# The first residual as identity matmuls in the projection's PSUM tile, a seventh C product on VectorE, and new emission orders

## The edit

The projection's PSUM tile now begins with the residual: TensorE multiplies the identity by the loaded residual and the projection accumulates on top. `wout` is scaled by 0.25 instead of 0.5, so the tile holds half of what the norm saw before, and the norm's epsilon is divided by 4. VectorE's addition goes, and the statistics and ScalarE's normalisation read the PSUM tile, which is held until the normalisation has read it. The product of mean and inverse deviation moves from VectorE to ScalarE, as three small instructions. In the 13 groups from 2 to 14, VectorE multiplies the states by C in seven units instead of six. All order tables are new; they are left out here.

```diff
     def on_vector(g, k):
...
-        return k % 16 in (3, 9, 15)
+        return k in (3, 8, 12, 17, 21, 26, 31)
...
-        eps = sb("eps", [P, 1])
-        warm = sb("warm", [P, 1])
+        eps = sb("eps", [P, 2])
+        mv1 = sb("mv1", [P, TT, 3])
...
-            ("outp", 0, "F", -1, ln1_inv, 2, 2),
+            ("outp", 0, "F", -1, x1_done, 2, 2),
...
+                def residual():
+                    pe.wait_ge(res_in, f.count(16, 16))
+                    take("outp", g, f)
+                    w = bank("outp", f).rearrange("p (t d) -> p t d", t=TT)
+                    for t in range(TT):
+                        mm(w[:, t, :], idn[:], x1[:, qar, t, :], start=(t == 0), stop=False, skip_group_check=True)
+
                 def out_proj(t, h):
...
                         pe.wait_ge(yg_done, f.count(J, J))
-                        take("outp", g, f)
...
                         last = mm(w[:, t, :], sk[:, qar, j, t * P:(t + 1) * P], wout[:, j, :],
-                                  start=(j == 0), stop=(j == J - 1))
+                                  start=False, stop=(j == J - 1), skip_group_check=True)
...
-                    af(wout[:], wout[:], ACT.Copy, scale=0.5).then_inc(prep_wout, 1)
+                    af(wout[:], wout[:], ACT.Copy, scale=0.25).then_inc(prep_wout, 1)
...
-                    af(root[:, 2, :], mv1[:, :, 1], ACT.Sqrt, bias=eps[:]).then_inc(ln1_root, 1)
+                    af(root[:, 2, :], mv1[:, :, 1], ACT.Sqrt, bias=eps[:, 1:2]).then_inc(ln1_root, 1)
+
+                def ln1_mean_down():
+                    act.wait_ge(ln1_stat, f.count(4, 4))
+                    af(mv1[:, :, 2], mv1[:, :, 0], ACT.Copy, scale=-1.0).then_inc(ln1_mean, 1)
+
+                def ln1_shift():
+                    act.wait_ge(ln1_inv, f.count(1, 1))
+                    act.wait_ge(ln1_mean, f.count(1, 1))
+                    for t in range(TT):
+                        af(shift[:, 0, t:t + 1], mv1[:, t, 2:3], ACT.Copy, scale=inv[:, 2, t:t + 1]).then_inc(ln1_moved, 1)
...
-                    act.wait_ge(ln1_inv, f.count(2, 2))
-                    af(x1[:, qar, t, :], x1[:, qar, t, :], ACT.Identity, bias=shift[:, 0, t:t + 1],
+                    act.wait_ge(ln1_moved, f.count(2, 2))
+                    w = bank("outp", f).rearrange("p (t d) -> p t d", t=TT)
+                    af(x1[:, qar, t, :], w[:, t, :], ACT.Identity, bias=shift[:, 0, t:t + 1],
...
-                def res_sum_up():
+                def res_stats():
                     dve.wait_ge(outp_ps, f.count(1, 1))
-                    dve.wait_ge(res_in, f.count(16, 16))
-                    stt(x1[:, qar], x1[:, qar], 2.0, bank("outp", f).rearrange("p (t d) -> p t d", t=TT),
-                        ALU.mult, ALU.add).then_inc(res_sum, 1)
-
-                def res_stats():
-                    dve.wait_ge(res_sum, f.count(1, 1))
+                    w = bank("outp", f).rearrange("p (t d) -> p t d", t=TT)
                     for t in range(TT):
-                        nc.vector.bn_stats(st1[:, t, :], x1[:, qar, t, :]).then_inc(ln1_stat, 1)
+                        nc.vector.bn_stats(st1[:, t, :], w[:, t, :]).then_inc(ln1_stat, 1)
...
-                def ln1_shift():
-                    dve.wait_ge(ln1_inv, f.count(2, 1))
-                    stt(shift[:, 0, :], mv1[:, :, 0], -1.0, inv[:, 2, :], ALU.mult, ALU.mult).then_inc(ln1_inv, 1)
```

More of the change, by code:

```diff
@@ L817, in body @@
[L817 to L820, removed]
+                    (9, "T", lambda: up(e, 6)),
+                    (10, "F", lambda: out_proj(0, 1)),
+                    (10, "T", lambda: gate(e, 8)),
+                    (10, "F", lambda: out_proj(1, 0)),
+                    (11, "F", lambda: out_proj(1, 1)),
@@ new lines, in body @@
+                    (21, "F", lambda: router(0)),
+                    (22, "F", lambda: (router(1), gate(f, 0))),
+                    (23, "P", lambda: bc(0)),
+                    (24, "P", lambda: d1(0)),
+                    (24, "F", lambda: gate(f, 1)),
+                    (25, "P", lambda: (d1(1), bc(1))),
+                    (26, "P", lambda: d2(0)),
+                    (27, "S", lambda: y_back(g, 0)),
+                    (27, "F", lambda: (gate(f, 2), up(f, 0))),
+                    (28, "P", lambda: d2(1)),
@@ new lines, in body @@
+                        (12, "P", lambda: in_proj(0, 1)),
+                        (13, "P", lambda: in_proj(1, 0)),
+                        (17, "P", lambda: in_proj(1, 1)),
+                        (23, "P", lambda: skip(q, 0, 0)),
+                        (24, "P", lambda: skip(q, 0, 1)),
+                        (25, "P", lambda: (bc(0), d1(0))),
+                        (26, "P", lambda: d1(1)),
+                        (27, "P", lambda: bc(1)),
+                        (28, "P", lambda: (d2(0), d2(1), skip(q, 1, 0))),
@@ new lines, in body @@
+                        (31, "P", lambda: skip(q, 1, 1)),
+                    ],
+                    0: [
+                        (3, "P", lambda: xnorm_turn()),
+                        (7, "P", lambda: in_proj(0, 0)),
+                        (8, "P", lambda: in_proj(0, 1)),
+                        (12, "P", lambda: (in_proj(1, 0), in_proj(1, 1))),
+                        (15, "P", lambda: bc(0)),
+                        (22, "P", lambda: (d1(0), d1(1), bc(1), d2(0))),
+                        (25, "S", lambda: y_back(g, 0)),
@@ new lines, in body @@
+                        (2, "F", lambda: y_back(f, 1)),
+                        (6, "F", lambda: y_back(f, 2)),
+                        (6, "S", lambda: (skip(g, 1, 0), skip(g, 1, 1))),
+                        (7, "P", lambda: xnorm_turn()),
+                        (9, "P", lambda: in_proj(0, 0)),
+                        (9, "F", lambda: y_back(f, 3)),
+                        (9, "P", lambda: in_proj(0, 1)),
+                        (9, "F", lambda: (residual(), out_proj(0, 0))),
+                        (11, "F", lambda: (out_proj(0, 1), out_proj(1, 0), out_proj(1, 1))),
@@ new lines, in body @@
+                        (14, "P", lambda: in_proj(1, 0)),
+                        (15, "P", lambda: in_proj(1, 1)),
+                        (19, "F", lambda: x1_turn()),
+                        (20, "F", lambda: router(0)),
+                        (22, "F", lambda: (router(1), gate(f, 0))),
+                        (22, "P", lambda: d1(0)),
+                        (23, "P", lambda: d1(1)),
+                        (23, "F", lambda: gate(f, 1)),
+                        (24, "P", lambda: bc(0)),
@@ new lines, in body @@
+                        (3, "S", lambda: (skip(g, 1, 0), skip(g, 1, 1))),
+                        (3, "T", lambda: gate(e, 4)),
+                        (4, "T", lambda: hid_turn(e, 2)),
+                        (5, "P", lambda: xnorm_turn()),
+                        (5, "T", lambda: (up(e, 4), down(e, 2, 0), gate(e, 5))),
+                        (6, "F", lambda: y_back(f, 2)),
+                        (7, "T", lambda: (hid_turn(e, 3), gate(e, 6))),
+                        (7, "F", lambda: y_back(f, 3)),
@@ new lines, in body @@
+                        (7, "T", lambda: up(e, 5)),
+                        (8, "P", lambda: in_proj(0, 0)),
+                        (8, "F", lambda: residual()),
+                        (8, "P", lambda: in_proj(0, 1)),
+                        (8, "F", lambda: out_proj(0, 0)),
+                        (9, "T", lambda: (gate(e, 7), up(e, 6))),
+                        (10, "F", lambda: out_proj(0, 1)),
+                        (10, "T", lambda: gate(e, 8)),
+                        (10, "F", lambda: out_proj(1, 0)),
@@ new lines, in body @@
+                        (11, "F", lambda: out_proj(1, 1)),
+                        (11, "T", lambda: hid_turn(e, 4)),
+                        (12, "T", lambda: gate(e, 9)),
+                        (13, "T", lambda: (up(e, 7), down(e, 2, 1))),
+                        (15, "T", lambda: down(e, 3, 0)),
+                        (16, "T", lambda: (down(e, 3, 1), hid_turn(e, 5), down(e, 4, 0), up(e, 8))),
+                        (17, "P", lambda: in_proj(1, 0)),
+                        (17, "T", lambda: hid_turn(e, 6)),
@@ new lines, in body @@
+                        (17, "P", lambda: in_proj(1, 1)),
+                        (17, "T", lambda: (up(e, 9), down(e, 4, 1))),
+                        (18, "T", lambda: down(e, 5, 0)),
+                        (19, "T", lambda: (hid_turn(e, 7), down(e, 5, 1))),
+                        (20, "T", lambda: down(e, 6, 0)),
+                        (20, "F", lambda: x1_turn()),
+                        (20, "T", lambda: down(e, 6, 1)),
+                        (21, "T", lambda: (down(e, 7, 0), down(e, 7, 1))),
@@ new lines, in body @@
+                        (28, "P", lambda: d2(1)),
+                        (28, "F", lambda: (up(f, 1), gate(f, 3), hid_turn(f, 0))),
+                        (30, "S", lambda: y_back(g, 1)),
```

(174 more changed lines are left out.)

1329 lines of the change are left out of this document (538 added, 791 removed).

## The program it belongs to

```python
def attn(resid):                                  # resid: (16, 256, 256)
    x = resid * rsqrt(mean(resid * resid, -1) + 1e-5) * norm_w
    skip, x = x @ W_skip.T, x @ W_in.T            # 512 channels each
    x = silu(causal_conv4(x) + conv_b)
    delta = softplus(x @ W_d1.T @ W_d2.T + b_d2)
    Bt, Ct = x @ W_Bm.T, x @ W_Cm.T               # 16 states each
    # h = exp(delta*A)*h + (delta*x)*B ;  y = sum over states of h*C, token by token
    y = (scan(x, delta, Bt, Ct) + x * W_D) * silu(skip)
    return resid + y @ W_out.T

x = resid
x = layernorm(x + attn(x))        # so the norm sees 2*resid + y @ W_out.T
x = layernorm(x + moe(x))         # 8 experts of width 176, top 2, and a shared one of width 352
```

## Where the time went without the edit

| What | Value |
|---|---|
| median of 3 runs (lowest to highest) | 1217.27 us (1215.23 to 1218.37) |
| the profiled execution's own time | 1215.33 us |
| span of the profiled execution | 1213.5 us |
| busy, TensorE matmul (PE) | 1139.8 us, 94% |
| busy, VectorE (DVE) | 1125.0 us, 93% |
| busy, GpSimd (POOL) | 1106.2 us, 91% |
| busy, ScalarE (ACT) | 1058.1 us, 87% |
| chain of work that ended last | PE 47%, ACT 27%, DVE 16%, issue 7%, POOL 2% |

### Its profile

One profiled execution on the slowest core, in us unless ns is written; L12 is line 12 of the kernel. 1 busy time (PEld: TensorE's weight loads), 2 busy tenths in 40 slices (PEclk: granted clock), 3 DMA queues, 4 the chain that ended last, 5 costly groups with the idle time before them and its releaser, 6 DMA issues.

```text
span 1213.5 us, 21174 instructions
## 1 busy us (share of the span) xinstructions
PE 1139.8 (94%) x6976; PEld 1003.0 (83%) x6976; DVE 1125.0 (93%) x1950; ACT 1058.1 (87%) x2336; POOL 1106.2 (91%) x662
## 2 busy tenths in 40 slices
PE   5567799999999999999999999999999999999997
PEld 3346599898988989898898988888888988889897
DVE  3999999999999999999999999999999999999842
ACT  5788899999999999999999999999999998897552
POOL 5999989999999999999999999999999999999600
PEclk9677999999999999999999999999999999999999
DMA  8303040402204040220404032040403103040000
GB/s 291 139 27 131 1 150 1 158 10 67 100 9 158 1 158 10 85 82 10 158 2 157 10 103 64 11 157 10 157 2 124 44 17 142 10 149 1 18 10 9
DMA packets 37148, 89.29 MB, mean 74 GB/s; under 512 B 4432, under 2 KB 19248, under 8 KB 37040
## 3 DMA queue, kind: packets, MB, share of 16 engines
q1 hardware_dynamic: 36464, 87.88, 21.4%
q10 hardware_dynamic: 576, 0.08, 0.0%
HBM read 83.22 MB, written 4.72 MB: 72 GB/s over the span
## 4 chain that ended last, share of the span: by engine, by line
PE 47%; ACT 27%; DVE 16%; issue 7%; POOL 2%; DMA 1%; DVEq 0%; ACTq 0%; POOLq 0%
ACT dA L1278 11%; PE yT L583 9%; PE ups L719 8%; PE ops L766 7%; PE gps L719 7%; DVE pr L1960 5%; PE work L629 4%; DVE work L1764 3%; PE work L613 3%; PE work L688 3%; DVE dA L1960 2%; ACT L1278 2%; PE ups L583 2%; ACT dx L1218 2%; ACT hT L1328 2%
## 5 line engine op out<-in xcount | busy, mean ns | idle before, releaser
L1704 POOL TENSOR_TENSOR dbx<-dx,Bb 128x1024 f32<-128x1024 f32 x256 | 608.9, 2379 | 15.7 <-DVE dA L1960 11.6
L1714 POOL TENSOR_TENSOR pr<-pr,Cb 128x512 f32<-128x512 f32 x396 | 503.1, 1289 | 6.4 <-DVE pr L1960 5.9
L1960 DVE TENSOR_TENSOR_SCAN pr<-dA,dbx 128x512 f32<-128x512 f32 x396 | 475.3, 1212 | 3.2 <-ACT dA L1278 2.5
L1278 ACT ACTIVATE dA<-dlt,amat 128x256 f32<-128x256 f32 x1024 | 444.1, 471 | 39.1 <-DVE pr L1972 21.8
L583 PE MATMUL yT<-idn,pr 128*128 128x128 f32 x2048 | 306.3, 280 | 13.8 <-POOL pr L1714 13.1
L583 PEld LDWEIGHTS yT<-idn,pr 128*128 128x128 f32 x2048 | 248.5, 144 | 53.1 <-POOL pr L1714 24.4
L766 PE MATMUL ops<-wdn,hT 128*128 128x256 f32 (+1 forms) x896 | 229.3, 380 | 0.0
L766 PEld LDWEIGHTS ops<-wdn,hT 128*128 128x128 f32 (+1 forms) x896 | 157.8, 190 | 13.2 <-ACT hT L1328 0.2
L1960 DVE TENSOR_TENSOR_SCAN dA<-dA,dbx 128x512 f32<-128x512 f32 x116 | 140.9, 1215 | 0.4 <-ACT dA L1278 0.3
L719 PE MATMUL ups<-wuh,x1Th 128*128 128x352 f32 x300 | 115.7, 386 | 5.8 <-ACT hT L1328 4.7
L719 PE MATMUL gps<-wgh,x1Th 128*128 128x352 f32 x310 | 115.9, 374 | 0.9 <-DVE hid L1887 0.8
(11 more groups left out here) (161 smaller groups left out, 1997.4 us busy)
## 6 DMA issues: line engine op xcount, KB each, us to landing
Bb<-bc_scratch SPq DMA_DIRECT2D x64, 512.0 KB, 7.1
Cb<-bc_scratch SPq DMA_DIRECT2D x64, 512.0 KB, 6.1
xr<-resid_dram SPq DMA_DIRECT2D x16, 256.0 KB, 2.6
x<-resid_dram SPq DMA_DIRECT2D x16, 256.0 KB, 2.6
out_dram<-ob SPq DMA_DIRECT2D x16, 256.0 KB, 4.9
wdn<-w_down_dram SPq DMA_DIRECT2D x1, 1664.0 KB, 14.6
wxin<-w_xin_dram SPq DMA_DIRECT2D x2, 512.0 KB, 6.0
hid<-w_gate_dram SPq DMA_DIRECT2D x1, 880.0 KB, 8.0
```

Source lines behind the costliest of these rows:

```text
L1278: ins = af(dA[m][:, n, :], dlt[:, par, j, :], ACT.Exp, scale=amat[:, j, ns:ns + 1])
L1704: nc.gpsimd.tensor_tensor(dbx[:, c % DRING], dx[:, gpar, j, :].unsqueeze(1).broadcast_to([P, QUAD, L]), Bb[:, qd * QUAD:(qd + 1) * QUAD, : ...
L1714: nc.gpsimd.tensor_tensor(pr[:, k % PR], pr[:, k % PR], Cb[:, n:n + 2, :], ALU.mult)\
L1960: nc.vector.tensor_tensor_scan(states, decays, dbx[:, c % DRING, n:n + 2, :].rearrange("p n t -> p (n t)"), 0.0, mul, add)\
```

## A guess before measuring

The prediction took GpSimd as the bound before and VectorE after, at about 69.2 us per group: 0.8 us less, times 13 to 14 groups some 10 to 11 us, giving 1207 us, range 1198 to 1217 us.

## Measured

Run time stayed within half a per cent, down by 0.26%.

The changed kernel took 1213.21 us (median of 9 runs, 1211.69 to 1217.75) against 1216.28 us for the kernel before beside it (9 runs): a ratio of 0.9974, 95% interval 0.9966 to 0.9983. It is faster, by 3.1 us, where 10 were forecast. The profiled execution took 1212.36 us with a span of 1210.6 us.

What follows compares the result with a forecast made beforehand.

Steps and rivals of the forecast that it cites:

- a few microseconds of real room: Steady part: TensorE's modelled 69.6 us per group overstates its load, so it was not taken as the tightest engine.
- The forecast saving of 0.8 us: Steady part: a group falls from about 70.0 to 69.2 us, over 13 to 14 groups some 10 to 11 us.
- GpSimd as the tightest engine: Steady part before the change: GpSimd busy 69.2 of 70.0 us per group, idle 0.8, its wait for scans small.
- VectorE as the new floor at 69.2 us: Steady part after the change: VectorE near 68.4 us busy plus 0.7 to 0.9 us idle sets the group time.
- GpSimd's relief: One C product of 1.27 us leaves GpSimd in each of 13 groups, 16.5 us in all, to about 68.0 us per group.
- TensorE's addition: Residual in the projection: two matmuls of 0.22 us more on TensorE, 0.43 us per group.
- The strongest way to the other side: TensorE bounds and the longer PSUM hold delays projections: 0.43 us for 16 groups, again in waits, about 1228 us; slower: 0.08.
- The ends of the run: Drain at the end: GpSimd idle, the norm's chain shorter by a few tenths of a microsecond, left out of the sum.

## Review

### Why the prediction was wrong

The direction was right and the size was not: 1207 us was forecast, with 1198 us as the low end and 1217 us as the high one, and 1213.21 us was measured. The gain clear of noise is 3.1 us and not 10.

**The main cause.** The prediction took GpSimd for the bound and credited its relief until VectorE's busy time stopped it, at 69.2 us per group; TensorE it passed over, with "a few microseconds of real room". The step that failed is this choice of the bound. A group fell from 70.32 to 69.83 us only, and there TensorE's own stream stopped it. From 400 to 960 us the chain of the changed kernel lies on TensorE alone, and with the identity matmuls that add the residual issued twice, 0.86 us more, a group took 0.75 us longer: TensorE had 0.1 us of slack left. An estimate from these numbers: TensorE needs about 69.7 us per group with the identity matmuls (69.83 - 0.1) and 68.9 without, so the kernel before left it about 1.4 us of room, of which 0.86 us went to the new matmuls. The forecast saving of 0.8 us, which would have made a group 69.5 us, did not fit. Nor was TensorE alone: with the identity matmuls left out a group still took 69.85 us, now through a loop from GpSimd over TensorE and ScalarE to the next group's first scan. In this kernel several such loops of dependencies and emission orders end within half a microsecond of each other. Over 12 groups the gain was 5.7 us; the first part of the run was 1.5 us longer and the last one 1.2 us.

**GpSimd as the tightest engine: wrong.** Its 69.2 us busy in a window of 70 made it look so. The prediction also called its own wait for scans small, but it had looked at the wait before the C products; with the wait before dbx, all of its 0.85 us per group was waiting for VectorE's scans. With one thing changed in the kernel before, a seventh C product on VectorE while the addition stayed there, GpSimd was relieved by 1.1 us per group and the kernel took 0.73 us longer per group, 71.05 us, while VectorE's busy time grew by 0.7 us and its idle time stayed at 1.5 us. The chain of waits of the kernel before had said so: it ran through GpSimd for 2% of the span, and from 60 to 1060 us not at all. The Trainium skill, page "Perfetto Trace Analysis", section "Identifying the Most-Contended Engine", says to take the engine with the highest occupancy first, and that TensorE's busy time is no good measure of its headroom; by that rule GpSimd, at 69.2 of 70 us, was the choice in the steady part. These runs do not bear the rule out in a steady part with four engines over 90% busy: the measurement decides.

**VectorE as the new floor at 69.2 us: mis-sized.** It was made of 68.4 us busy and 0.8 us idle. The group before lasts 70.32 us and not the 70.0 us that the prediction took as equal to the window, so VectorE's 68.5 us in a window are 68.8 us per group; after the change it was busy 68.86 us and idle 0.97 us, 69.83 us in all. VectorE's gain of a product and loss of an addition did cancel, as forecast. What fell is its idle time, from 1.5 us to 1.0. Whether the new orders brought this is not shown; no run had the old orders with both moves, or the new orders alone. One thing that the prediction left out may have helped: in the kernel before, loads of ScalarE's tables, 1.28 us each, lie on the chain of waits, and the new orders need six of them per group instead of eight. Nor is VectorE's busy time a floor by itself: with the identity matmuls out, 0.5 us less on VectorE at unit 17 left a group at 69.87 us.

**GpSimd's relief: more than half of it turned into idle time.** GpSimd's busy time fell by 1.16 us per group, near the 1.27 forecast, and the group by 0.49 us, so the other 0.67 us became idle time. Its listed waits grew from 0.85 to 1.35 us, 1.2 of them for VectorE's dx at the end of the group. The relief was needed all the same: with only six products on VectorE the changed kernel took 70.95 us per group, with 47% of the chain on GpSimd.

**TensorE's addition: put at half its real size.** The two fp32 matmuls show as four records of 0.216 us, 0.86 us per group and not 0.43. The Trainium skill, page "FP8 and Floating Point Precision", section "TensorE Precision Notes", gives true fp32 as 4 passes through the array; the trace shows two records per matmul, of 256 columns and 0.216 us each, twice the 0.11 us of a 128-column transpose, and does not show passes. Left out, the matmuls gave nothing back: TensorE waited instead, longest for ScalarE's copy of hT, and GpSimd's loop is as long. So the residual costs nothing in the steady part as placed; a second pair cost 0.75 us per group.

**The strongest way to the other side, TensorE as the real bound: half right.** Its sum was off: twice 0.43 us in 16 groups is 13.8 us, about 1231 us and not 1228. In the changed kernel TensorE is full to 0.1 us, and its share of the chain rose from 47% to 84%. It had room in the kernel before, so its new work did not lengthen a group, but it kept the group from shrinking further.

**The ends of the run.** The prediction left the end out as a small gain. From the first scan of group 14 on, the changed kernel took 203.5 us against 202.3; without the identity matmuls 203.1, with them twice 206.1. So about 0.4 us of the loss there may be the residual's, by one execution each, and the rest stays with the new orders or is open. The 1.5 us of the start is not settled: kernels with the start of the changed one had their first scan of group 2 between 168.2 and 173.2 us, those with the old start at 167.1 and 167.5 us. The two latest, 172.1 and 173.2 us, are the executions with the lowest granted TensorE clock, 0.973 and 0.972 over the span against 0.976 to 0.979 in the others.

### What to carry to other kernels

In a software pipeline where every engine is over 90% busy, find the loop that closes over one period and ask which engine's time lies on it; here an engine at 99% that shows 2% in the chain of waits gave nothing when it alone was relieved. The converse does not hold: in the changed kernel GpSimd showed 1%, and 1.27 us more on it cost 1.12 us. Expect the next loops close behind: here three reliefs in turn (0.9 us of TensorE, 0.9 of GpSimd, 1.3 of TensorE) brought 0, 0.2 and 0.2 us per group. Work moved to a full engine is free only where it falls into a wait of that engine, so look for such a wait before choosing the place; and take the period from start to start, since the 0.3 us between a window of 70 us and the group was more than half of the gain per group.

### What was not expected of the hardware

- Adding and taking away were not symmetric in this kernel: 0.86 us more on TensorE cost 0.75 us per group, 0.86 us less gave nothing.
- ScalarE's three new instructions on 1 or 2 elements per partition took 190 to 281 ns, so what replaced one VectorE instruction of 0.15 us cost 0.75 us of ScalarE per group (190 + 2 x 281 ns). It went unnoticed, since two table loads of 1.28 us per group fell away with the new orders.
- A VectorE product over 1 column of each of two states instead of 256 took 141 ns instead of 671.
